# Block 0 of the attention inside the setup rounds, and the order of SyncE's loads of the adjacency and W1

**Profiler page.** How to read it: one execution, slowest core, us unless ns; L and a number is a source line. 1 busy time by engine, 2 the same in 40 slices (tenths; PEclk the granted TensorE clock), 3 DMA queues, 4 the chain that set the end, 5 groups by cost and what they waited for, 6 DMA issues and landing times.

```text
span 500.3 us, 17194 instructions
## 1 busy us (share of the span) xinstructions
PE 451.0 (90%) x5449; PEld 389.7 (78%) x5450; DVE 419.4 (84%) x1310; ACT 302.5 (60%) x701; POOL 251.4 (50%) x301
## 2 busy tenths in 40 slices
PE   6765899999999999999999999999899999999920
PEld 5543799999999999999999999987667777777710
DVE  3887769899999999999999999787499889898916
ACT  4787666766666666666766666731366665666610
POOL 6885105263462725437263452734057667667740
PEclk9899999999999999999999999999999999999975
DMA  8900686755739466472653716741233333333128
GB/s 337 250 14 0 246 324 223 285 176 217 273 127 347 149 231 212 177 283 69 225 168 132 249 49 253 315 149 34 48 78 90 90 77 82 87 78 85 19 84 326
DMA packets 30479, 83.28 MB, mean 166 GB/s; under 512 B 6415, under 2 KB 21616, under 8 KB 25700
## 3 DMA queue, kind: packets, MB, share of 16 engines
q1 hardware_dynamic: 22324, 74.26, 43.3%
q0 software_dynamic: 4320, 6.89, 4.1%
q10 hardware_dynamic: 3792, 1.60, 1.5%
HBM read 72.01 MB, written 12.74 MB: 169 GB/s over the span
## 4 chain that ended last, share of the span: by engine, by line
PE 72%; DVE 8%; issue 5%; POOL 5%; DMA 4%; ACT 2%; SPq 2%; DVEq 1%; POOLq 0%; ACTq 0%
PE score L653 20%; PE acc L671 8%; PE acc L675 7%; PE acc L673 7%; PE score L650 7%; PE acc L806 6%; PE score L826 3%; PE route L826 3%; PE score L799 2%; POOL w_sb L492 2%; PE score L815 2%; DMA w_sb<-yt 2%; PE spare L815 2%; DVE fx L1323 1%; DVE plo L1124 1%
## 5 line engine op out<-in xcount | busy, mean ns | idle before, releaser
L653 PE MATMUL score<-big 128*128 (+1 forms) x1014 | 157.1, 273 | 0.0
L934 ACT ACTIVATE p<-score 128x512 f32<-128x512 f32 x169 | 101.1, 598 | 73.8 <-PE score L653 55.1
L1124 DVE TENSOR_TENSOR plo<-p,phi 128x512 f16<-128x512 f32 x169 | 120.1, 719 | 13.6 <-ACT phi L935 11.0
L671 PE MATMUL acc<-fx,phi 128*128 128x129 f16 x676 | 124.4, 219 | 1.9 <-DVE plo L1124 1.9
L675 PE MATMUL acc<-fx,plo 128*128 128x129 f16 x676 | 124.8, 222 | 0.0
L673 PE MATMUL acc<-fx,phi 128*128 128x128 f16 x676 | 124.2, 219 | 0.0
L575 POOL DMA_INDIRECT yt<-fx,big x83 | 82.1, 989 | 51.2 <-ACT fx L995 34.0
L935 ACT ACTIVATE phi<-score 128x512 f16<-128x512 f32 x169 | 100.5, 595 | 0.0
L650 PE MATMUL score<-idm,big 128*128 128x128 bf16 x676 | 92.7, 219 | 0.5 <-DVE big L1071 0.5
L653 PEld LDWEIGHTS score<-big 128*128 128x128 f16 x1014 | 84.9, 98 | 3.8
L541 POOL DMA_INDIRECT xs<-pay,posi x52 | 66.7, 1283 | 26.1 <-DVE posi L1216 14.0
(11 more groups left out here) (161 smaller groups left out, 860.5 us busy)
## 6 DMA issues: line engine op xcount, KB each, us to landing
big<-adj_in SPq DMA_DIRECT2D x26, 1664.0 KB, 7.4
w_sb<-w_in SPq DMA_DIRECT2D x8, 1032.0 KB, 9.8
big<-xs SPq DMA_DIRECT2D x125, 32.5 KB
big<-w_in SPq DMA_DIRECT2D x1, 3328.0 KB
xs<-padrow SPq DMA_DIRECT2D x1, 2080.0 KB, 19.3
w_sb<-yt SPq DMA_DIRECT2D x4, 512.0 KB, 5.1
big<-w_in SPq DMA_DIRECT2D x1, 1664.0 KB
big<-w_in SPq DMA_DIRECT2D x2, 768.0 KB
```

The costliest lines, as they stand in the source:

```text
L653: last = mm(o, qk[:, a, cols], qk[:, c, ds(b * 256, 256)], start=False, stop=(n == 2 and j == 1), skip_group_check=True)
L671: mm(acc[odd][:, i, 0:D + 1], phi[:, r, w], fx[:, t, D:FXC], start=(t == 0 and i == 0), stop=False, skip_group_check=True)
L934: A(p32[:, r, :], score[r][:, :], ACT.Exp)
L1124: V.tensor_tensor(plo[:, r, :], p32[:, r, :], phi[:, r, :], ALU.subtract).then_inc(lo_s, 1)
```

**Old kernel.**

| | before |
|---|---|
| median of 3 runs | 504.93 us (504.82 to 505.17) |
| the profiled execution's own time | 502.04 us |
| span of its profile | 500.3 us |
| TensorE matmul busy | 451.0 us, 90% |
| VectorE busy | 419.4 us, 84% |
| ScalarE busy | 302.5 us, 60% |
| GpSimd busy | 251.4 us, 50% |

**Reference program.**

```python
f  = layernorm(x)
Qn = cos_normalize(f @ Wq.T);  Kn = cos_normalize(f @ Wk.T)
att = softmax(where(adj > 0, Kn @ Qn.T, -9e15), axis=1)      # 3327 x 3327
x  = x + 0.5 * (att @ f) + 0.5 * f       # rows without an edge: att @ f is replaced by f
z  = layernorm(x)
top2, idx = top_k(z @ Wr + br, 2);  gates = softmax(top2)    # 64 experts
x  = x + sum over the two chosen experts e of
         gate * (relu(z @ W1[e] + b1[e]) @ W2[e] + b2[e])
```

**Change tried.** The scores, exponentials, low parts and accumulation of block 0 become stages of the setup rounds: in round `i` they work on pair `i-3` (scores, exponentials) and `i-4` (low part, accumulation). The rounds run up to 16 instead of 13. Block 0 uses only the score banks 2 and 3, since banks 0 and 1 take the transposes of the features (now both in bank 0) and one of the projections (which leaves the accumulator of block 0). The four mask conversions of block 0 go to rounds 1 to 4 and those of block 1 to rounds 8 to 11. SyncE orders the adjacency of blocks 1 and 2 first, then waits for the end of the setup and sends one part of W1 ahead of each adjacency block from 3 to 10.

```diff
--- before.py
+++ after.py
@@ -187,9 +187,9 @@
         spare = ctx.enter_context(nc.psum_tensor("spare", [P, 512], fp32))
         route = ctx.enter_context(nc.psum_tensor("route", [P, 512], fp32))
-        ftp = [score[0], score[1]]
+        ftp = [score[0][:, 0:2 * P], score[0][:, 2 * P:4 * P]]
         accf = [a[:, :, :].rearrange("p i n -> p (i n)") for a in acc]
-        qkp = [accf[0], spare[:, :]]
+        qkp = [score[1][:, :], spare[:, :]]
         qtp = [a.rearrange("p (u w n) -> p u w n", u=2, w=2) for a in (accf[1], route[:, :])]
         xtp = [score[0], score[1]]
@@ -285,15 +285,23 @@
-        def slot(b_odd, k):
-            return SLOTS[b_odd * PAIRS + k]
-
-        def since(b_odd, k):
+        def slot(b, odd, k):
+            if isinstance(b, int) and b == 0:
+                return 2 + k % 2
+            return SLOTS[odd * PAIRS + k]
+
+
+        def since(b, odd, k):
             n = 1
             while True:
                 q = k - n
-                odd = b_odd if q >= 0 else 1 - b_odd
-                if slot(odd, q % PAIRS) == slot(b_odd, k):
+                if isinstance(b, int) and b * PAIRS + q < 0:
+                    return n
+                if q >= 0:
+                    before = slot(b, odd, q)
+                else:
+                    before = slot(b - 1, 1 - odd, q + PAIRS)
+                if before == slot(b, odd, k):
                     return n
                 n += 1
@@ -334,7 +342,7 @@
             return qk_parts[:, :, part, 256 * m:256 * m + 256].rearrange("p w (u n) -> p u w n", u=2)
-        def setup_rounds(stages, start=-4, stop=PAIRS + 1):
+        def setup_rounds(stages, start=-4, stop=PAIRS + 4):
             for i in range(start, stop):
                 for lag, stage in stages:
                     if 0 <= i - lag < PAIRS:
@@ -374,15 +382,19 @@
                   .then_inc(ypad_s, 16)
             W1P = N_EXP * W1C // 8
-            with sp.Fori(1, 9) as b:
+            for b in (1, 2):
                 for s in range(2):
                     sp.wait_ge(mask_s, b * 2 + (s - 1))
                     load_adj(b * 2 + s, s)
-                sp.wait_ge(qtc_s, PAIRS)
-                sp.wait_ge(fx_s, PAIRS)
-                sp.dma_start(w1_sb[:, ds((b - 1) * W1P, W1P)], w1_in[:, ds((b - 1) * W1P, W1P)])\
+            sp.wait_ge(qtc_s, PAIRS)
+            sp.wait_ge(fx_s, PAIRS)
+            with sp.Fori(3, 11) as b:
+                sp.dma_start(w1_sb[:, ds((b - 3) * W1P, W1P)], w1_in[:, ds((b - 3) * W1P, W1P)])\
                   .then_inc(w1_in_s, 16)
-            with sp.Fori(9, BLOCKS) as b:
+                for s in range(2):
+                    sp.wait_ge(mask_s, b * 2 + (s - 1))
+                    load_adj(b * 2 + s, s)
+            with sp.Fori(11, BLOCKS) as b:
                 for s in range(2):
                     sp.wait_ge(mask_s, b * 2 + (s - 1))
                     load_adj(b * 2 + s, s)
@@ -632,17 +644,19 @@
             def scores(b, odd, k):
                 p = b * PAIRS + k
-                r = slot(odd, k)
+                r = slot(b, odd, k)
                 if isinstance(b, int) and b == 0:
                     pe.wait_ge(qtc_s, k + 1)
                     if k == 0:
-                        pe.wait_ge(ft_s, PAIRS)
                         pe.wait_ge(mask0_s, 2)
                     if k == PAIRS // 2:
                         pe.wait_ge(mask_s, 2)
                 elif k == 0:
+                    if isinstance(b, int) and b == 1:
+                        pe.wait_ge(ft_s, PAIRS)
+                        pe.wait_ge(qn_s, PAIRS)
                     pe.wait_ge(mask_s, b * 2 + 2)
-                pe.wait_ge(exp_s, p - since(odd, k) + (1 + CREDIT))
+                pe.wait_ge(exp_s, p - since(b, odd, k) + (1 + CREDIT))
                 for j in range(2):
                     o = score[r][:, 256 * j:256 * j + 256]
                     cols = slice((2 * k + j) * P, (2 * k + j + 1) * P)
@@ -656,13 +670,11 @@
             def accumulate(b, odd, k):
                 p = b * PAIRS + k
-                r = slot(odd, k)
+                r = slot(b, odd, k)
                 if k == 0 and not (isinstance(b, int) and b < 2):
                     pe.wait_ge(accread_s, b - 1)
                 if isinstance(b, int) and b == 0:
                     pe.wait_ge(fx_s, k + 1)
-                    if k == 0:
-                        pe.wait_ge(qn_s, PAIRS)
                 pe.wait_ge(lo_s, p + 1)
                 for j in range(2):
                     t = 2 * k + j
@@ -711,12 +723,17 @@
             def first_scores(m):
+                scores(0, 0, m)
+
+            def first_accumulate(m):
+                if m >= PAIRS - 2:
+                    scores(1, 1, m + 2 - PAIRS)
+                accumulate(0, 0, m)
                 if m == PAIRS - 1:
-                    scores(0, 0, 0)
-
-            setup_rounds(((-1, transpose_f), (1, first_scores), (1, transpose_qk), (-1, project)))
-            scores(0, 0, 1)
-            scores(0, 0, 2)
+                    scores(1, 1, 2)
+
+            setup_rounds(((-1, transpose_f), (3, first_scores), (1, transpose_qk), (-1, project),
+                          (4, first_accumulate)))
             def body(b, odd, routed=True, ahead=True):
                 for k in range(PAIRS):
@@ -728,7 +745,6 @@
                         scores(b + 1, 1 - odd, k + 3 - PAIRS)
                     accumulate(b, odd, k)
-            body(0, 0, routed=False)
             body(1, 1)
             with pe.Fori(1, (BLOCKS - 1) // 2) as it:
                 for u in range(2):
@@ -928,9 +944,9 @@
             def exps(b, odd, k):
                 p = b * PAIRS + k
-                r = slot(odd, k)
+                r = slot(b, odd, k)
                 act.wait_ge(score_s, p + 1)
-                act.wait_ge(pv_s, p - since(odd, k) + (1 + CREDIT))
+                act.wait_ge(pv_s, p - since(b, odd, k) + (1 + CREDIT))
                 A(p32[:, r, :], score[r][:, :], ACT.Exp)
                 A(phi[:, r, :], score[r][:, :], ACT.Exp).then_inc(exp_s, 1)
@@ -950,12 +966,10 @@
             def first_exps(m):
-                if m == PAIRS - 1:
-                    exps(0, 0, 0)
-
-            setup_rounds(((-1, normalise), (0, squares), (-1, copy_ft), (1, first_exps), (1, qk_high),
+                exps(0, 0, m)
+
+            setup_rounds(((-1, normalise), (0, squares), (-1, copy_ft), (3, first_exps), (1, qk_high),
                           (-1, f_high)))
-            body(0, 0, routed=False, first=1)
             body(1, 1)
             with act.Fori(1, (BLOCKS - 1) // 2) as it:
                 for u in range(2):
@@ -1104,24 +1118,32 @@
                 V.tensor_tensor(qk_part(m, 1), qtp[m % 2], qk_part(m, 0), ALU.subtract).then_inc(qtc_s, 1)
-            def first_mask(m):
-                n = m - (PAIRS - 4)
-                if n >= 0:
+            def first_masks(m):
+                if 1 <= m < 5:
+                    n = m - 1
                     c = convert(n % 2, 0, n % 2, n // 2, 2)
                     c.then_inc(mask0_s if n < 2 else mask_s, 1)
-
-            setup_rounds(((-2, row_shift), (0, sum_squares), (-5, row_moments), (1, qk_low), (0, normalise_qk),
-                          (1, first_mask)), start=-5)
+                if 8 <= m < 12:
+                    n = m - 8
+                    c = convert(2 + n // 2, 1, n // 2, n % 2, 2)
+                    if n % 2:
+                        c.then_inc(mask_s, 1)
+
+
+            def low(b, odd, k):
+                p = b * PAIRS + k
+                r = slot(b, odd, k)
+                dve.wait_ge(exp_s, p + (1 + CREDIT))
+                V.tensor_tensor(plo[:, r, :], p32[:, r, :], phi[:, r, :], ALU.subtract).then_inc(lo_s, 1)
+
+            def first_low(m):
+                low(0, 0, m)
+
+            setup_rounds(((-2, row_shift), (0, sum_squares), (4, first_low), (-5, row_moments), (0, first_masks),
+                          (1, qk_low), (0, normalise_qk)), start=-5)
             dve.wait_ge(const_s, 1)
             dve.wait_ge(w_in_s, 48)
-
-
-            def low(b, odd, k):
-                p = b * PAIRS + k
-                r = slot(odd, k)
-                dve.wait_ge(exp_s, p + (1 + CREDIT))
-                V.tensor_tensor(plo[:, r, :], p32[:, r, :], phi[:, r, :], ALU.subtract).then_inc(lo_s, 1)
             def gate_values(e, odd):
@@ -1236,7 +1258,6 @@
                             c.then_inc(mask_s, 1)
-            body(0, 0, routed=False, counted=False, conv=(5, 7, 9, 10))
             body(1, 1, counted=False)
             start = count[0]
             with dve.Fori(1, (BLOCKS - 1) // 2) as it:
```

**Estimate beforehand.** ScalarE was taken to bound the setup rounds: start at about 21 us, nine rounds of 4.55 us to 62, 12 us more to 74 instead of 76.7; gain about 2.4 us after slack, 502.5 us, between 499.0 and 505.5.

**After the run.** Run time went down by 1.3%.

| | before | after |
|---|---|---|
| median (four runs each) | 504.88 us (503.84 to 505.17) | 497.79 us (495.24 to 498.87) |
| ratio, 95% interval | | 0.9868 (0.984 to 0.9896) |
| span of the profiled execution | 500.3 us | 493.5 us |
| first exponential of block 0 | 51.11 us | 22.45 us |
| exponential of pair 4 of block 1 | 78.40 us | 72.45 us |

The account below looks back on a forecast made before the run.

Parts of the forecast that it names:

- TensorE's end of block 0 decides, and all behind it moves along: From 56.28 us TensorE is the limit, 1.57 us a pair; block 0 ended near 76.7 us before, later stages unchanged.
- ScalarE sets the new rounds, VectorE stays just below: Setup rounds 3 to 11: ScalarE takes about 4.55 us a round, VectorE with low parts and masks just under that.
- ScalarE waits half a microsecond a round for scores behind the transposes: Setup rounds 3 to 11: exponentials wait on scores queued behind feature transposes on TensorE, an estimated half microsecond a round.
- Some 2.85 us a round: ScalarE's own work in a setup round before; two exponentials of 0.60 us each raise it to 4.05 us.
- The rounds with block 0 begin at about 21 us: Setup: masks add some 0.7 us each to rounds 1 and 2, so round 3 begins at about 21 us.
- the tail: After round 11: last transposes, then pairs 9 to 12 with three scores of block 1 between, given 12 us.
- The sum: Block 0: nine rounds of 4.55 us end at 62 us, 12 us more end it near 74 instead of 76.7.
- the old end: End of block 0 in the kernel before, put at about 76.7 us from thirteen pairs on TensorE.
- The lists that wait for each other all round: Rival: in-order lists of ScalarE, VectorE and TensorE make nine rounds 5.1 us each, about 507 us; slower had chance 0.18.
- The favourable case: Setup rounds with block 0: scores never hold ScalarE, rounds take 4.1 us, about 499 us; no chance of its own.
- W1 comes later and costs nothing: Loads: W1 arrives later but is needed much later, so its cost is nothing.

**Why the prediction was wrong: the direction was right, the cost of a round too high.**

The main cause of the measured outcome, 6.7 us less, is that TensorE, the limit from block 0 on, now does most of block 0's matmuls in the time in which it stood idle in the setup rounds (65% busy before, 78% after), while those rounds grow only from 3.06 to 4.04 us. The masks and loads do not carry it: with both in place and block 0 left behind the setup, the kernel took 504.35 us beside 503.97 of before (ratio 1.0012, 0.9984 to 1.0041).

The prediction said 502.5 us, in a range of 499.0 to 505.5: a gain of 2.4 us where 6.7 came. Point by point:

- *TensorE's end of block 0 decides, and all behind it moves along.* Right. In the profiles pair 4 of block 1 is 5.95 us earlier, the last exponential of the attention 6.04 us.
- *ScalarE sets the new rounds, VectorE stays just below.* Right for rounds 4 to 7; half right for 8 to 11, where a chain of VectorE and GpSimd through the row norms and masks is as long (4.08 us). With the scores put ahead of the feature transposes in TensorE's list, ScalarE's rounds 4 to 7 shrank to about 3.6 us on the mean (round 3 did not), while that chain stayed at 4.0 to 4.1 us from round 8 on. The prediction puts no price on GpSimd in the new rounds.
- *ScalarE waits half a microsecond a round for scores behind the transposes.* Right: 0.49 us. The wait was reasoned out; its size was set without a number behind it, so that it came so close is partly luck.
- *"Some 2.85 us a round" of ScalarE's own work before, 4.05 with the exponentials.* **This is the step that failed.** The 2.85 came from a window of 5 us with 4.66 us busy, 1.6 rounds long, that happened to hold 12 of ScalarE's instructions; its neighbours in the kernel before hold 10 (fourth of the busy times, then the count):

```profile
20.00:25.00 5.00, 3.17 (x18) 2.22 (x19) 4.21 (x13) 3.77 (x10) 3.98 (x8) 1.00 1.24 190
30.00:35.00 5.00, 3.56 (x18) 2.36 (x18) 4.79 (x16) 3.99 (x10) 3.90 (x8) 1.00 0.02 3
```

  Over 25 us ScalarE was busy 20.93 us, 84%: 2.56 us a round. And the two exponentials were put in at 0.60 us each, their durations, where each costs 0.47 to 0.50 us from one start to the next. The work with them is 3.55 us, not 4.05; with the wait of 0.49 us a round takes 4.04 us instead of the 4.55 forecast. Over nine rounds that is 4.6 us.
- *The rounds with block 0 begin at about 21 us, the tail takes 12 us.* They began at 20.2 us, and the tail, from 56.55 us, where round 11 ends, to 69.81 us, where block 0 and the first three scores of block 1 are made, took 13.3 us. The 12 us were set without a working. The predicted chains are there: TensorE stands before a transpose of q and k (L641) and before accumulations (L683) in its timeline of the kernel after, and ScalarE idles up to 1.75 us before an exponential:

```profile
58.15 0.66 PE L641 MATMUL route<-id,w_sb 128*128 128x128 f32 x4 [0.51 <-DVE w_sb L1113]
59.43 0.22 PE L683 MATMUL acc<-fx,phi 128*128 128x129 f16 x1 [0.63 <-DVE plo L1137]
64.23 0.22 PE L683 MATMUL acc<-fx,phi 128*128 128x129 f16 x1 [0.55 <-DVE plo L1137]
```

- *The sum.* Forecast: 21 + 41 + 12 = 74 us against 76.7 before. Measured: 69.81 us (20.2 + 36.4 + 13.3 in rounded terms), against 75.76 us before (the prediction counted the last pair in full, where only its accumulation is left). That is 5.95 us, as the landmark shows. Against the forecast difference of 2.7 us the shorter rounds gave 4.6 us and the early start 0.8 more; the longer tail took back 1.3 and the old end, 0.9 us sooner than reckoned, the rest.
- *The rivals.* The lists that wait for each other all round, at 5.1 us a round, did not come: ScalarE's round holds one wait. The favourable case, rounds of 4.1 us, was tied to scores that never hold ScalarE; the round came to 4.04 us although they do hold it. By the prediction's own terms that case ends block 0 at 69.9 us, 6.8 us earlier, and gives about 498 us instead of the 499 written down, so that the range stopped short of it.
- *W1 comes later and costs nothing.* No cost is seen: behind the attention the kernel after took 172.0 us, the kernel before 172.8. But the order has a use that the prediction did not see: with the old order in the changed kernel VectorE waited 2.22 us in block 1 for the adjacency of block 2, and block 2 began about 1.8 us later in that profile. By the times (ratio 0.9893, 0.9873 to 0.9914, beside 0.9868, 0.984 to 0.9896) this is not settled.
- *The earlier masks.* With the masks of block 0 alone moved to rounds 1 to 4 the kernel took 502.7 us beside 504.01 (ratio 0.9968, 0.9948 to 0.9987), so their places are worth something on their own. In the change they are a condition of the overlap.

What stays open: 0.8 us of the difference of the two spans lies behind the attention, inside the scatter of that stage (172.0 to 174.5 us). The new places of the feature transposes and projections in the banks, which the overlap needs, were not run alone.

**What to carry to other kernels.**

When the limiting engine of one stage idles in the stage before, moving its work there pays as long as the earlier stage grows by less than the work that it takes in: here 0.98 us a round, for 1.57 us of TensorE's time. Nine rounds of that difference are 5.3 us, an estimate, of the 5.95 us by which block 1 comes earlier. The Trainium skill, "Perfetto Trace Analysis", section "Optimization Strategy", says that regimes with different most-contended engines may gain by interleaving; here they did, by 6.7 us. For the cost of a round, count an engine's work from start to start over whole rounds, and not from a short window or from added durations: that error was worth 4.6 us, more than the whole gain that was forecast.

**What was not expected of the hardware.**

A clamp of 128x4 values on GpSimd took 1.50 us instead of 0.23 while VectorE ran a low part and a mask conversion, and ended within 0.05 us of the conversion's end. With one of the two alone it was held for that one. In the changed kernel, in a round without a mask, it took 0.60 us and ended 0.09 us behind the low part:

```profile
38.34 0.68 DVE L1137 TENSOR_TENSOR plo<-p,phi 128x512 f16<-128x512 f32 x1
38.51 0.60 POOL L503 TENSOR_SCALAR w_sb<-w_sb 128x4 f32<-128x4 f32 x1 [0.36 <-DVE w_sb L1107]
```

In the kernel with the early masks and loads but block 0 behind the setup it took 0.93 us and ended 0.08 us behind the conversion:

```profile
42.93 1.02 DVE L1075 TENSOR_SCALAR big<-big 128x1664 bf16<-128x1664 int32 x1
43.10 0.93 POOL L495 TENSOR_SCALAR w_sb<-w_sb 128x4 f32<-128x4 f32 x1 [0.85 <-DVE w_sb L1097]
```

Such a wait shows in these profiles as a long instruction and not as idle time, so it looks like work of GpSimd. It made the row norms' chain 4.08 us long, and so set the rounds with the masks of block 1 (8 to 11) once ScalarE's wait was gone.
